# One core: weight preparation placed inside the first attention, and the last batch's normalisation tile by tile

## The diff under test

`prepare` is gone; its work is part of `attend`, so one barrier less. The context, the first key weight and x of batch 0 are loaded first. The first batch's projections follow `FIRST_PASS`, over eight banks. The rounding of the FFN weights is steps of its own: `FR` (row maxima and scales, VectorE), `FA` (scaling, ScalarE), `FI` (rounding, VectorE), `G`, `U`, `D` (TensorE transposes and their copies); `QUANT_AFTER` puts them behind steps of iterations 0 and 1. The hardware loop is written out, the cut context has two buffers in turn, and x is loaded in four groups as its place, which the FFN weights borrow, comes free. In the last batch GpSimd adds beta to x ahead, and each tile is taken through both layer norms alone on VectorE.

```diff
-FIRST_WEIGHTS = ("L0_xattn_Wq", "L0_xattn_Wk", "L0_xattn_Wv", "L1_xattn_W_kT", "L1_xattn_W_vT", "L1_xattn_W_qT")
+FIRST_WEIGHTS = ("L1_xattn_W_kT", "L1_xattn_W_vT", "L0_xattn_Wk", "L0_xattn_Wv", "L0_xattn_Wq", "L1_xattn_W_qT")
-def prepare(m, sb):
...
+FIRST_PASS = ("C0 C1 k1a LN k1b v1a v1b k0a N k0b v0a FRgate v0b X0 X1 FAgate FRup q0a q0b").split()
+QUANT_AFTER = ({"S1": ("FIgate",), "E0": ("FAup",), "T0": ("FRdown",), "k1b": ("FAdown",), "v1a": ("GA",), "v1b": ("FIup",),
+                "X0": ("GB",), "k0a": ("UA",), "q0a": ("UB",)},
+               {"S1": ("FIdown",), "v1a": ("DA",), "v1b": ("DB",)})
+def sequence():
+    seq = [(t, 0) for t in FIRST_PASS]
+    for p in range(B):
+        for t in ORDER:
+            b = p + (t in NEXT) - (t in BEFORE)
+            if 0 <= b < B:
+                seq.append((t, b))
+            if p < 2:
+                seq += [(f, 0) for f in QUANT_AFTER[p].get(t, ())]
+    return seq
+FIRST_BANKS = (2, 3, 4, 5, 6, 7, 0, 1, 2, 3)
...
-    cT = sb("cT", [P, 2, KC, S], F32R)
+    cT = [sb("cT", [P, 2, KC, S], F32R), nc.alloc_sbuf_tensor_at("cT_odd", [P, 2, KC, S], F32R, offset=m["early_at"])]
...
         @block.sync
+            fetch(0)
+            load_first(0)
+            load_x(0)
+            for n in range(1, 6):
+                load_first(n)
...
+            load_quant("gate")
+            fetch_mask(0)
+            load_quant("up")
+            load_x(1)
+            load_quant("down")
...
         @block.scalar
+                elif t[:2] == "FA":
+                    k = t[2:]
+                    act.wait_ge(inv_done, QUANT.index(k) + 1)
+                    for c in range(chunks[k][0]):
+                        last = act.activation(w_in[k][:, c, :], w_in[k][:, c, :], ACT.Identity, bias=round_c[:, 0:1],
+                                              scale=w_inv[k][:, c:c + 1])
+                    last.then_inc(rounded, 1)
...
+            for t, b in SEQUENCE[:2]:
+                step(t, b)
+            cut(0)
+            cut(1)
+            for n, (t, b) in enumerate(SEQUENCE[2:]):
+                step(t, b)
+                if b == 0 and n < len(FIRST_PASS):
+                    for late in {"k1a": (2,), "k1b": (3, 4), "N": (5,)}.get(t, ()):
+                        cut(late)
...
         @block.vector
+            def first_half(q):
+                dve.wait_ge(con_out, ST * (B - 1) + q + 1)
+                chain.link(nc.vector.bn_stats(stats[:, q, :], context[:, q, :]))
+                nc.vector.bn_aggr(mv_c[:, q, :], stats[:, q, :]).then_inc(ln_c, 1)
+                dve.wait_ge(ln_c, B + q)
+                nc.vector.scalar_tensor_tensor(xn[:, q, :], context[:, q, :], mv_c[:, q, 0:1], row["gamma_row"][:, :],
+                                               ALU.subtract, ALU.mult)
+            def second_half(q):
+                row_q = x[:, (B - 1) * ST + q, :]
+                dve.wait_ge(rs_c_done, B + q)
+                dve.wait_ge(beta_added, 1)
+                chain.link(nc.vector.scalar_tensor_tensor(row_q, xn[:, q, :], rs_c[:, q:q + 1], row_q, ALU.mult, ALU.add))
+                chain.link(nc.vector.bn_stats(stats[:, q, :], row_q))
+                nc.vector.bn_aggr(mv_x[:, q, :], stats[:, q, :]).then_inc(ln_2, 1)
+                dve.wait_ge(ln_2, B + q)
+                chain.link(nc.vector.tensor_scalar(xn[:, q, :], row_q, mv_x[:, q, 0:1], None, ALU.subtract))
+                chain.link(nc.vector.tensor_reduce(edge[:, q:q + 1], xn[:, q, :], AX_X, ALU.max, apply_absolute_value=True))
...
                 elif t[0] == "V":
+                    if b == B - 1:
+                        first_half(q)
+                        for ready in ((), (), (0, 1), (2,))[q]:
+                            second_half(ready)
...
-            walk(step, dve.Fori, chain)
+            for t, b in SEQUENCE:
+                step(t, b)
+            second_half(ST - 1)
+            dve.wait_ge(rs_2_done, B)
+            nc.vector.tensor_copy(m["mean"][:, late], mv_x[:, :, 0])
+            nc.vector.tensor_copy(m["rstd"][:, late], rs_2[:, :])
+            chain.link(nc.vector.tensor_tensor(edge[:, :], edge[:, :], rs_2[:, :], ALU.mult))
+            nc.vector.tensor_reduce(m["row_max"][:, 0, B - 1:B], edge[:, :], AX_X, ALU.max,
+                                    apply_absolute_value=True).then_inc(max_done, 1)
...
         @block.gpsimd
+            def add_beta():
+                pool.wait_ge(xn_done, B)
+                nc.gpsimd.tensor_tensor(x[:, (B - 1) * ST:B * ST, :], x[:, (B - 1) * ST:B * ST, :],
+                                        row["beta_row"][:, :].unsqueeze(1).broadcast_to([P, ST, D]), ALU.add)\
+                    .then_inc(beta_added, 1)
...
             cut_context(0)
+            cut_weight(0)
+            cut_weight(1)
...
+            cut_weight(2)
             rstd_x(0)
+            for n in range(3, 6):
+                cut_weight(n)
...
             add_context(B - 2)
+            add_beta()
+            rstd_tile(0)
+            rstd_tile(1)
             rstd_2(B - 2)
+            rstd_tile(2)
+            rstd_tile(3)
+            pool.wait_ge(ln_2, B - 1 + ST)
+            rstd(rs_2[:, :], shift_2[:, :], mv_x, 1, rs_2_done)
```

More of the change, by code:

```diff
@@ L135, in build @@
         m = {"nc": nc, "A": A, "out": out, "sem": sem}
+        m["x_at"] = -(-nc.sbuf_base // 32) * 32
         m["x"] = sb("x", [P, B * ST, D])
@@ L177, in build @@
                 m["row"] = {k: sb(k, [P, D], F32, first) for k in ("v0_row", "v1_row", "gamma_row", "beta_row")}
-                for phase in (prepare, attend):
-                    with ExitStack() as own:
-                        phase(m, lambda n, s, d=F32: sb(f"{phase.__name__}_{n}", s, d, own))
+                attend(m, lambda n, s, d=F32: sb(f"attend_{n}", s, d, first))
             m["h_at"] = -(-nc.sbuf_base // 32) * 32
@@ L351 @@
 BEFORE = ("POST", "L2", "L3")
-JOBS = [t for t in ORDER if t in NEXT and t not in ("LN", "N", "C0", "C1")]
-HI_JOBS = [t for t in JOBS if t[:2] != "v1"]
+QUANT_AFTER = ({"S1": ("FIgate",), "E0": ("FAup",), "T0": ("FRdown",), "k1b": ("FAdown",), "v1a": ("GA",), "v1b": ("FIup",),
[11 more added lines that the diff above has]
+    return seq
+SEQUENCE = sequence()
+JOBS = [(t, b) for t, b in SEQUENCE if t[0] in "Xkqv" or t[0] in "GUD"]
+HI_JOBS = [j for j in JOBS if j[0][0] in "XkqU" or j[0][:2] == "v0"]
+HI_JOBS = [j for j in JOBS if j in set(HI_JOBS)]
+FIRST_BANKS = (2, 3, 4, 5, 6, 7, 0, 1, 2, 3)
+LO_JOBS = [j for j in JOBS if j[0][0] != "U"]
 def attend(m, sb):
@@ L386, in attend @@
     eps_c, minus_one = sb("eps_c", [P, ST]), sb("minus_one", [P, ST])
+    edge = sb("edge", [P, ST])
+    round_c = sb("round_c", [P, 1])
+    raw = [nc.alloc_sbuf_tensor_at(f"raw{n}", [P, KC, D], F32, offset=prob_at + n * KC * D * 4 if n < 4
+                                   else scored_at + (n - 4) * KC * D * 4) for n in range(6)]
+    dst = [W[n] for n in (WK1, WV1, WK0, WV0, WQ0)] + [m["Wq1"]]
+    chunks = {"gate": (IC, D), "up": (IC, D), "down": (KC, I_FF)}
+    late_rows = m["x_at"] + 3 * ST * D * 4
+    w_in = {k: nc.alloc_sbuf_tensor_at(f"{k}_in", [P, *chunks[k]], F32, offset=late_rows + n * IC * D * 4)
+            for n, k in enumerate(QUANT)}
+    ints_at = {"gate": m["early_at"] + 2 * KC * S * 4, "up": m["early_at"] + 2 * KC * S * 4 + IC * D * 2, "down": late_rows + 2 * ST * D * 4}
+    w_int = {k: nc.alloc_sbuf_tensor_at(f"{k}_int", [P, *chunks[k]], BF16, offset=ints_at[k]) for k in QUANT}
+    w_top = {k: sb(f"{k}_top", [P, chunks[k][0]]) for k in QUANT}
+    w_inv = {k: sb(f"{k}_inv", [P, chunks[k][0]]) for k in QUANT}
+    scale = {"gate": m["gate_s"], "up": m["up_s"], "down": m["down_s"]}
     ctx_sem, mask_sem = sem("ctx_in_sem"), sem("mask_in_sem")
@@ L396, in attend @@
     x_new, ln_2, rs_2_done, chain_s, pool_s = sem("x_new"), sem("ln_2"), sem("rs_2_done"), sem("attend_chain"), sem("attend_pool")
-    x_rest = sem("x_rest")
+    beta_added = sem("beta_added")
     x_normed, max_done = sem("x_normed"), sem("attend_max_done")
-    passed = {k: sem(f"attend_passed_{k}") for k in ("sp", "dve", "act")}
-    NJ, NHI = len(JOBS), len(HI_JOBS)
-    bank = lambda t: psum[JOBS.index(t) % 2]
+    raw_in = [sem(f"raw_in{n}") for n in range(6)]
+    ffn_in = {k: sem(f"{k}_in_sem") for k in QUANT}
+    ident_step, hi_done, lo_done, int_done = sem("ident_step"), sem("w_hi_done"), sem("w_lo_done"), sem("int_done")
+    inv_done, rounded = sem("w_inv_done"), sem("w_rounded")
+    k1b_in, first_in, rest_in = sem("k1b_in"), sem("first_in"), sem("rest_in")
+    x_in = [sem(f"x_in{n}") for n in range(4)]
+    x_group = lambda b: (0, 1, 1, 2, 2, 3, 3, 3)[b]
+    place = {j: n for n, j in enumerate(JOBS)}
+    full = lambda t, b: place[t, b] + 1
+    hi_place, lo_place = ({j: n + 1 for n, j in enumerate(js)} for js in (HI_JOBS, LO_JOBS))
+    hi, lo = (lambda t, b: hi_place[t, b]), (lambda t, b: lo_place[t, b])
+    bank_no = lambda n: FIRST_BANKS[n] if n < len(FIRST_BANKS) else n % 2
```

(174 more changed lines are left out.)

331 lines of the change are left out of this document (102 added, 229 removed).

## The computation

```python
def reference(x, ctx, mask, ...):
    x = x + L0_xattn(layernorm(x), ctx, ctx, mask)     # one head: softmax(QK'/16, masked) V, then layernorm*gamma+beta
    x = x + L0_ffn(layernorm(x))                       # gate/up/down weights and activations fake-quantised to int8
    x = x + L1_xattn(layernorm(x), ctx, ctx)           # 16 heads
    x = x + L1_ffn(layernorm(x))                       # scan over t of a gated state
    return x

def _act_fake_quant(x, clip):      # one scale from the maximum over all batches
    scale = sigmoid(clip) * max(abs(x)) / 127
def _weight_fake_quant(w):         # one scale for each row
    scale = max(abs(w), axis=1) / 127
    return clip(round(w / scale), -128, 127) * scale
```

## Where the time went without the edit

| | |
|---|---|
| time, three runs | 1128.26, 1132.75, 1136.16 us (median 1132.75) |
| profiled execution: its own time / span | 1128.15 us / 1126.4 us |
| granted clock of TensorE, mean | 0.949 of full speed |
| busy: TensorE / VectorE / ScalarE / GpSimd | 947.1 (84%) / 845.4 (75%) / 676.7 (60%) / 286.4 us (25%) |

### Profiler output for the unedited kernel

The page is one execution under the profiler, slowest core; times in us unless marked ns, Lnnn a source line. Parts: engine busy times, 40 slices in busy tenths (PEclk is TensorE's granted clock), DMA queues, the critical chain, the costliest instruction groups (busy, mean ns, idle before and its releaser), DMA issues.

```text
span 1126.4 us, 19897 instructions
## 1 busy us (share of the span) xinstructions
PE 947.1 (84%) x6610; PEld 603.6 (54%) x6610; DVE 845.4 (75%) x1716; ACT 676.7 (60%) x1160; POOL 286.4 (25%) x301
## 2 busy tenths in 40 slices
PE   1799999999277477769998999999999999999990
PEld 0688777778132145534444555555555555554660
DVE  5488888888779858857788687786877878785237
ACT  4345665565378679313676677666677667676523
POOL 3114545445242244416000010111101111020204
PEclk9999999999689879975999999999999999999995
DMA  7633333233001104341222212122122122210004
GB/s 226 207 109 105 99 106 89 87 117 99 10 28 37 32 7 140 119 120 41 69 67 70 53 55 69 51 56 64 47 67 62 45 70 53 54 36 2 1 5 149
DMA packets 76428, 82.35 MB, mean 73 GB/s; under 512 B 41152, under 2 KB 55360, under 8 KB 76352
## 3 DMA queue, kind: packets, MB, share of 16 engines
q1 hardware_dynamic: 74608, 79.20, 24.2%
q10 hardware_dynamic: 1744, 2.16, 0.6%
HBM read 54.34 MB, written 26.48 MB: 72 GB/s over the span
## 4 chain that ended last, share of the span: by engine, by line
PE 44%; DVE 7%; ACT 3%; issue 1%; DMA 0%; POOL 0%; POOLq 0%; ACTq 0%; DVEq 0%
PE banks L1811 13%; PE banks L1854 10%; PE banks L1833 10%; PE banks L1842 3%; DVE heads_minus_max L1606 3%; PE banks L1901 2%; PE banks L1821 2%; ACT heads_prob L1490 2%; PE banks L1870 1%; PE banks L1876 1%; DVE xwo L1712 1%; PE banks L1865 1%; DVE heads_stats L1640 1%; DMA heads_values<-v_scratch 0%; DVE heads_xn L1652 0%
## 5 line engine op out<-in xcount | busy, mean ns | idle before, releaser
L1606 DVE TENSOR_REDUCE heads_minus_max<-banks 128x1 f32<-128x512 f32 x512 | 339.8, 687 | 112.1 <-PE banks L1842 106.7
L1490 ACT ACTIVATE heads_prob<-banks 128x512 f32<-128x512 f32 x512 | 296.1, 597 | 179.2 <-PE banks L1833 174.3
L1854 PE MATMUL banks<-heads_prob,heads_values 128*32 128x512 f32 x1024 | 138.1, 612 | 0.0
L1842 PE MATMUL banks<-k_stack,q_stack 48*128 48x512 f32 x256 | 111.7, 463 | 10.8 <-DMA heads_values<-v_scratch 9.7
L1842 PE MATMUL banks<-heads_k_stack,heads_q_stack 48*128 48x512 f32 x256 | 111.2, 459 | 4.5 <-DVE heads_minus_max L1606 4.4
L1833 PE MATMUL banks<-q_stack,k_stack 50*128 50x512 f32 x256 | 108.2, 447 | 1.7 <-ACT heads_prob L1490 1.7
L1833 PE MATMUL banks<-heads_q_stack,heads_k_stack 50*128 50x512 f32 x256 | 102.4, 430 | 5.4 <-ACT heads_prob L1490 4.7
L1752 POOL TENSOR_TENSOR heads_gate_i<-heads_gate_i,heads_gate_g 128x1024 f32<-128x1024 f32 x7 | 16.9, 2410 | 260.8 <-ACT heads_gate_g L1521 260.8
L1833 PEld LDWEIGHTS banks<-q_stack,k_stack 50*128 50x128 f32 x256 | 46.1, 190 | 64.7 <-ACT heads_prob L1490 45.1
L1811 PE MATMUL banks<-heads_x_parts,weights 64*128 64x512 f32 x504 | 76.0, 403 | 0.4 <-ACT heads_gate_i L1521 0.4
L1833 PEld LDWEIGHTS banks<-heads_q_stack,heads_k_stack 50*128 50x128 f32 x256 | 45.2, 184 | 57.2 <-ACT heads_prob L1490 48.3
(11 more groups left out here) (276 smaller groups left out, 1953.0 us busy)
## 6 DMA issues: line engine op xcount, KB each, us to landing
mask_in<-in_mask SPq DMA_DIRECT2D x8, 1024.0 KB, 5.3
k_scratch<-attend_k SPq DMA_DIRECT2D x64, 128.0 KB
q_scratch<-h SPq DMA_DIRECT2D x32, 256.0 KB
v_scratch<-attend_v SPq DMA_DIRECT2D x32, 168.0 KB, 6.2
heads_values<-v_scratch SPq DMA_DIRECT2D x32, 168.0 KB
ctx_in<-in_ctxT SPq DMA_DIRECT2D x8, 512.0 KB, 6.3
x<-in_x SPq DMA_DIRECT2D x8, 512.0 KB, 5.9
k_stack<-k_scratch SPq DMA_DIRECT2D x32, 128.0 KB
```

Source lines behind the costliest of these rows:

```text
L1490: nc.scalar.activation(prob[:, kc % 2, head, :], s2[st % 2], ACT.Exp, scale=0.25).then_inc(s["exp_done"], 1)
L1606: nc.vector.tensor_reduce(minus_max[:, tile, head:head + 1], s1[st % 2], AX_X, ALU.max, negate=True).then_inc(s["max_done"], 1)
L1842: nc.tensor.matmul(s1[st % 2], q_st[g][at, slot, tile * P:(tile + 1) * P], k_st[g][at, slot, :], start=True, stop=True).then_inc(s["s1_ful ...
L1854: last = nc.tensor.matmul(out_bank[32 * j:32 * j + 32, :], values[:, g, kc, VW * j:VW * j + 32], prob[:, kc % 2, j, :], start=(kc == 0), s ...
```

## Timing with the edit

The kernel now needs 0.79% less time.

The changed kernel takes 1122.05 us (median of 15 runs, 1119.3 to 1127.73), the kernel before 1132.62 us (15 runs, 1124.96 to 1140.33). The ratio is 0.9921, 95% interval 0.9899 to 0.9942: 10.6 us less by the medians, 0.8%.

A forecast was written before the change was run, and what follows sets the result against it. TensorE and VectorE together were taken to bound the attention; transfers, VectorE and ScalarE in turn the preparation. 1132.75 us less 23.5 at the start, plus 8 coming back, zero at the end, gave 1117 us, range 1107 to 1126.

The forecast's parts named there:

- The start: Ahead of the attention's first scores: context and key weight loaded first put the first scores at about 31 us, 23.5 us earlier.
- 20 to 21 us of products: Between first product and first scores: the products there were counted at another 20 to 21 us after the first product.
- What comes back: First two batches: preparation work moved there overflows the idle time and holds others up, losing 8 us, between 4 and 13.
- VectorE's 12 us of rounding: First two batches: of VectorE's 7.73 + 6.18 us of preparation, about 12 us move there.
- 7.5 us of VectorE's time: First two batches, about 58 us long: at the middle stretch's shares VectorE has 7.5 us free.
- The end: From last context tile to the FFN's first operation, 16.8 us before: zero change, give or take 2 us.
- The reason that the prediction gave: End of the last batch: the first tiles' steps stand ahead of the last probability split; part of the zero estimate.
- The sum: Whole kernel: 1132.75 - 23.5 + 8 = 1117 us, range 1107 to 1126.

## Afterwards

### Why the time fell by 10.6 us, and where the prediction went wrong

**The main cause.** The attention's first products no longer wait for the whole preparation, and their data is loaded first: the first product ran at 9.40 us instead of 34.48, the first scores at 34.27 instead of 54.64. With the loads alone put back in the old order, weights ahead of the context, the kernel took 1133.99 us, ratio 1.0003 to the kernel before: without the new order the change is worth nothing. The first scores then still came 8.3 us earlier than before the change (46.30), but by the FFN's first operation that was lost again (304.22 against 304.38). The new order brings this operation forward by 11.7 us (304.22 to 292.56), and the whole change by 11.8.

That the order alone would do it is not shown, and nothing speaks for it: before the change the context was not touched until 31.35 us, when the preparation's program had ended. The new order in the old sequence of programs was not run.

The other parts were measured one at a time and need not add up. VectorE's markers (semaphore increments as instructions of their own), which went with the hardware loop, give 6.3 us: put back, they move the FFN's first operation to 298.90. Putting the rounding behind the first scores costs 3.4 us against doing all of it ahead, and the tile-by-tile end about 1.3; both are differences of single traces.

**The start: right in kind, 3.1 us too large.** The prediction put the first product at 9 to 10 us; it came at 9.40. It then counted 20 to 21 us of products to the first scores, as in the kernel before, hence 31 us and 23.5 won. It was 24.9 us, 34.27, and 20.4 won. This is the step that failed: the row maxima and the scaling, which the change puts into this very stretch, are not in its term for the stretch. With the rounding left out, the first scores came at 30.67. VectorE reads the gate's maxima at 23.95, and the remainder of the transposed x waits behind them, so that the first query products start 2.0 us later than without the rounding (28.03 against 26.01). TensorE has then stood still for 4.17 us instead of 2.12, and runs these products at 0.57 of its clock, in 4.59 us instead of 3.00. The two differences, 2.0 and 1.6 us, are the whole 3.6. (Another trace of the same code up to there has the first scores at 33.49, so these figures are good to some 0.8 us.)

**What comes back: 8 us, right by cancellation.** The prediction let VectorE's 12 us of rounding fill what is idle in two batches and overflow, with stalls, by 8; the stretch from the first scores to the last transposes did grow by 8.0. But the rounding costs 12.2 there (236.4 against 224.2 us without it), 8.6 in batch 0 and 3.4 in batch 1. Against it stand 4.2 us that the prediction did not see (224.2 against 228.4 before the change): the markers, worth 6.3 by themselves, less some 2.3 by which batch 0 without the rounding is longer than before. That the sum is right is luck. The step behind it is wrong: the prediction took 7.5 us of VectorE's time in two batches as free for the rounding, and none was to be had. The rounding made VectorE busy for 9.7 us more in these batches (54.70 against 45.01 us), and they took 12.0 us longer. An example: a row maximum of 1.6 us stands ahead of the remainder that frees a bank, and TensorE waits 2.96 us for the bank.

The Trainium skill's page Perfetto Trace Analysis, section Optimization Strategy, says that with several regimes performance may be improved by interleaving them. The whole change, which interleaves the preparation with the attention, took 10.6 us off, and in that the page and the measurement agree. How far the rounding reaches into the batches did not matter: with all of it ahead of the first scores the kernel took 1121.78 us, against 1122.05 spread.

**The end: zero, right.** From the last transposes to the FFN 21.34 us passed before and 21.89 after; with the old end put back 20.6. The reason that the prediction gave holds too: steps of the first tiles stand ahead of the last split of probabilities, which starts 3.6 us later than with the old end (275.32 against 271.75), and what follows the split is 2.1 us shorter.

**The sum.** 1117 us was forecast and 1122.05 measured, inside the range of 1107 to 1126. Of 15.5 us that the prediction wanted at the FFN's first operation, 11.8 came: 3.1 are missing at the first scores, 0.6 at the end. The low clock after the gaps explains little of it: extra products that held it at 1.00 up to 56 us brought the first scores 2.0 us forward, but the FFN's first operation only 0.7.

### What to carry to other kernels

Before moving work to hide it, look at what the first product waits for and load that first: without the new order of the loads nothing was gained here (1133.99 us, ratio 1.0003). Idle shares of an engine in a pipeline that waits in order need not be room for added work (here 9.7 us of it took 12.0, with 13.0 idle); price it by what it delays at the place where it is put, and try leaving it out once. A loop's markers between dependent operations are worth counting when a loop is written out.

### What the hardware showed unasked

A semaphore increment standing by itself between two VectorE operations of which the second needs the first cost about a quarter of a microsecond each (8.4 us in 32 places; none without it; 6.9 with it put back), while the operations behind it kept their 0.69 us. The Trainium skill's page VectorE: DVE Perf Modes, section The DRAIN you can't avoid, says that a semaphore after each of a row of copies costs nothing extra; these markers stand as instructions of their own, and there the measurement decides.

After 4.17 and 2.96 us without products TensorE was granted 0.57 and 0.58 of its clock in the next 4 to 8 us; with products in those gaps it kept 1.00.
